# Spare TensorE matmuls around the first stages of a three-layer feature-crossing tower

**Trace summary.** The page is one execution under the profiler, slowest core; times in us unless marked ns, Lnnn a source line. Parts: engine busy times, 40 slices in busy tenths (PEclk is TensorE's granted clock), DMA queues, the critical chain, the costliest instruction groups (busy, mean ns, idle before and its releaser), DMA issues. The chain is left out here.

```text
span 345.1 us, 6193 instructions
## 1 busy us (share of the span) xinstructions
PE 290.9 (84%) x2512; PEld 185.2 (54%) x2512; DVE 276.7 (80%) x160; ACT 149.6 (43%) x397; POOL 273.1 (79%) x166
## 2 busy tenths in 40 slices
PE   0004848999999999999999999999999999979985
PEld 0002525655555556666565666665656567556654
DVE  0014919999999999799999999799999985498830
ACT  1003172737273636437272729154545455280412
POOL 4777878899899897895989887977989995958930
PEclk9999696999999999999999999999999999999999
DMA  7486979596958394939476767649394920840000
GB/s 210 96 298 247 378 230 385 205 398 217 344 200 328 112 383 129 402 111 331 180 273 256 281 256 279 265 152 372 99 378 152 391 79 19 322 198 1 2 0 2
DMA packets 21807, 77.30 MB, mean 224 GB/s; under 512 B 4145, under 2 KB 11185, under 8 KB 13458
## 3 DMA queue, kind: packets, MB, share of 16 engines
q1 hardware_dynamic: 16018, 73.47, 55.8%
q0 software_dynamic: 4096, 1.06, 2.8%
q10 hardware_dynamic: 1664, 2.36, 2.4%
HBM read 74.78 MB, written 2.10 MB: 223 GB/s over the span
## 5 line engine op out<-in xcount | busy, mean ns | idle before, releaser
L290 DVE TENSOR_TENSOR z<-ps_x,wide 128x2048 f32<-128x2048 f32 x111 | 248.3, 2282 | 41.2 <-DMA wide<-x_rows 24.0
L444 PE MATMUL ps_y<-z,w 128*64 128x256 f32 x1776 | 211.7, 390 | 46.4 <-DVE z L290 46.1
L444 PEld LDWEIGHTS ps_y<-z,w 128*64 128x64 f32 x1776 | 128.1, 140 | 122.1 <-issue 49.8
L234 POOL TENSOR_TENSOR z_own<-x_copy,wide 128x2048 f32<-128x2048 f32 x33 | 150.5, 4566 | 19.1 <-PE ps_y L444 10.2
L219 POOL DMA_INDIRECT x<-in_tables_dram,idx x128 | 122.0, 953 | 35.3 <-issue 34.3
L322 ACT ACTIVATE ps_x<-ps_y 64x256 f32<-64x256 f32 x128 | 45.7, 357 | 117.0 <-PE ps_y L444 114.3
L444 PE MATMUL ps_y<-z_own,w 128*64 128x256 f32 x528 | 62.1, 379 | 0.0
L322 ACT ACTIVATE x_copy<-ps_y 64x256 f32<-64x256 f32 x128 | 48.5, 379 | 3.2
L444 PEld LDWEIGHTS ps_y<-z_own,w 128*64 128x64 f32 x528 | 38.1, 137 | 18.9
L322 ACT ACTIVATE x<-ps_y 64x256 f32<-64x256 f32 x32 | 12.2, 380 | 44.6 <-PE ps_y L444 44.2
L322 ACT ACTIVATE both<-ps_y 64x256 f32<-64x256 f32 x64 | 24.2, 379 | 1.6
(11 more groups left out here) (12 smaller groups left out, 18.1 us busy)
## 6 DMA issues: line engine op xcount, KB each, us to landing
wide<-x_rows SPq DMA_DIRECT2D x64, 1024.0 KB, 8.8
base<-x_rows SPq DMA_DIRECT2D x16, 256.0 KB, 2.9
x<-in_tables_dram,idx POOLq DMA_INDIRECT x128, 4.5
x_rows<-x SPq DMA_DIRECT2D x16, 128.0 KB, 1.8
w<-in_w_dram ACTq DMA_DIRECT2D x1, 1024.0 KB, 7.7
top<-in_W_top_dram ACTq DMA_DIRECT2D x1, 512.0 KB, 8.0
top1a<-in_W_top_dram ACTq DMA_DIRECT2D x1, 256.0 KB, 7.0
w<-in_w_pairs_dram ACTq DMA_DIRECT2D x1, 160.0 KB, 2.6
```

Of the source, the lines that this page charges most:

```text
L234: nc.gpsimd.tensor_tensor(z_own[:, n % OWN_SLOTS], one[:].unsqueeze(1).broadcast_to([P, 4, PW]), wide[part % WIDE_SLOTS][:, 4 * g:4 * g + ...
L290: nc.vector.tensor_tensor(z[:, n % ZSLOTS], one.unsqueeze(1).broadcast_to([P, 4, PW]), wide[part % WIDE_SLOTS][:, a:b, :], ALU.mult).then_ ...
L444: mm = nc.tensor.matmul(ps_y[K * c:K * c + K, bank, 0:HALF], weights, moving[:, c * HALF:(c + 1) * HALF], start=t == 0, stop=t == total - 1)
```

**Old kernel.**

| what | before |
|---|---|
| median of three runs (range) | 347.77 us (346.95 to 347.94) |
| the profiled execution: its time, its span | 346.86 us, 345.1 us |
| busy over the span: PE, DVE, POOL, ACT | 290.9, 276.7, 273.1, 149.6 us |
| mean granted TensorE clock (share of full speed) | 0.979 |
| busy from 66 to 100 us: PE, DVE, POOL | 32.64, 33.41, 30.40 us of 34.00 |
| busy from 260 to 300 us: PE, DVE, POOL | 38.56, 31.25, 34.31 us of 40.00 |
| the four `wide` loads of part 1 begin to be issued | 33.89 us |
| the four `wide` loads of part 2 begin to be issued | 49.11 us |
| relu of the first two stages that VectorE needs starts (ACT) | 31.42 us, 45.09 us |
| first relu of (layer 0, part 1) starts (ACT) | 49.03 us |
| VectorE starts (layer 1, part 1) | 50.62 us |
| VectorE ends the first product of (layer 0, part 2) | 60.10 us |

**Task.**

```python
e = jnp.stack([tbl_0[ids[:, 0]], ..., tbl_31[ids[:, 31]]], axis=1)   # (512, 32, 16)
x0 = xk = e
outs = []
for W in (W0, W1, W2):
    xk = jax.nn.relu(jnp.einsum('bmd,bhd,mhk->bkd', x0, xk, W))
    outs.append(jnp.sum(xk, axis=2))
z = jnp.concatenate(outs, axis=1)
h = jnp.concatenate([z, dense_ctx], axis=1)
h = jnp.maximum(h @ W_top1 + b_top1, 0.0)
h = jnp.maximum(h @ W_top2 + b_top2, 0.0)
y = h @ W_top3
```

**Change tried.** TensorE now waits for `x0_ready` (ScalarE's copy of the first `base`) as well as for `w0_ready`, and then runs 8 pairs of matmuls on layer-0 weights into the bank `ps_mlp`, ahead of the first stage. It runs 7 more pairs behind stage 0, which is (layer 0, part 0), and 7 behind stage 2, which is (layer 0, part 1). Nothing reads their results; a pair covers both column halves, as the pairs of a stage do.

```diff
+SPARE_FIRST, SPARE = 8, {0: 7, 2: 7}
...
+            def spare(pairs):
+
+                for _ in range(pairs):
+                    for c in range(2):
+                        nc.tensor.matmul(ps_mlp[K * c:K * c + K, 0:HALF], w0[:, 0],
+                                         w0[:].rearrange("p t k -> p (t k)")[:, 0:HALF], start=True, stop=True)
+
             pe.wait_ge(w0_ready, 1)
+            pe.wait_ge(x0_ready, 1)
+            spare(SPARE_FIRST)
             for n, (layer, part) in enumerate(STAGES):
...
                     mm.then_inc(z_used, 1)
+                spare(SPARE.get(n, 0))
```

**Predicted.** The first 55 us were taken as one chain of TensorE, ScalarE's relu and VectorE; about 3.6 us gained there, cut to 2.3 us by part 2's transfer, should reach the end: 345.5 us, range 344.0 to 347.2.

**Outcome.** The edit saved 1.0% of the run time.

| | before | changed |
|---|---|---|
| median of six runs each (range) | 347.36 us (345.05 to 347.99) | 343.49 us (342.48 to 346.23) |
| ratio, 95% interval | | 0.9899, 0.9858 to 0.9940 |
| the profiled execution: its time, its span | 346.86, 345.1 us | 346.23, 344.4 us |
| mean granted TensorE clock of the profiled execution | 0.979 | 0.986 |

The change makes the kernel about 1.0% faster, some 3.5 us by the ratio, with an interval of 0.6 to 1.4%. Beside the experiments the kernel before took 346.47 to 346.69 us (medians of 19 to 25 runs), so its first three runs, 347.77 us, were on the high side.

What follows compares the result with a forecast made beforehand.

Steps and rivals of the forecast that it cites:

- the spare matmuls fill TensorE's idle time and lift its clock: Before stages 0, 1 and 3: eight pairs end near 27 us, stage 0 gains 1.7 us, stage 1 stays fast.
- VectorE would begin (layer 1, part 1) at 47.0 us: After stage 1, whose end comes about 3.6 us earlier, VectorE starts (layer 1, part 1) at 47.0 instead of 50.6 us.
- part 2's transfer cuts the early gain: Part 2's wide tiles land near 55.5 us, so VectorE's first product of (layer 0, part 2) moves only from 57.8 to 55.5.
- the gain then lasts to the end because VectorE has no gaps: From that product on VectorE is busy nearly without a gap (33.41 of 34 us), so 2.3 us should reach the end.
- Transfers do not hang on TensorE here: Early wide-tile transfers: part 1's landed at 40.29 us, 6.4 us after issue, so part 2's should land near 55.5 us.
- later bounds that swallow gain: Later in the kernel, GpSimd's gathers or TensorE at 260 us could swallow the gain; no separate chance given.

**Why the prediction was wrong.**

The forecast was 345.5 us, a gain of 2.3 us, with a range of 344.0 to 347.2 us; the measured medians are 347.36 and 343.49 us, a ratio of 0.9899 or about 3.5 us. The direction held, the size did not. The main cause of the outcome is two gains that add up: in the two profiled executions VectorE ran 1.95 us ahead after the first stages, thanks to TensorE's clock, and won another 1.25 us at the last part's transfer, which a shifted instruction fetch let come sooner (its wait there fell from 2.87 to 1.60 us): 3.20 us in all.

- That the spare matmuls fill TensorE's idle time and lift its clock: right. The forecast had the first eight pairs end near 27 us, and they were done 0.74 us before the z at 27.1 us; the first group of stage 0 took 1.95 instead of 3.34 us; the granted clock from 35 to 40 us went from 0.50 to 1.00. That they ended in time was partly luck: in five traces with these eight pairs they took 5.00 to 6.64 us, and in two of them the first group of stage 0 began late for it, by 0.5 us with these eight pairs alone and by 0.9 us with 12 tiny pairs added ahead of all. With all spare matmuls cut from 256 to 16 columns the first group of stage 0 took 3.68 us, and VectorE began (layer 1, part 1) at 50.57 us as before (50.62), so it is the work of these matmuls that counts.
- That VectorE would begin (layer 1, part 1) at 47.0 us: right within 0.5 us (47.48).
- That part 2's transfer cuts the early gain, as it lands near 55.5 us: right as a mechanism, off in size. It began to be issued 0.76 us later than before (49.87 against 49.11 us), took 6.6 us and released VectorE at 56.46 us, 1.35 us ahead of before instead of 2.3. That 1.90 us of gain passed on is due to a gap of 0.47 us behind it, which only the kernel before has. With the first eight pairs alone the cut showed again: a wait of 1.75 us, and 1.08 us passed on.
- That the gain then lasts to the end because VectorE has no gaps: right. 1.90 us at 68 us was 1.95 us at 284.5 us.
- "Transfers do not hang on TensorE here": this step failed. TensorE's own instructions come by DMA too, and one of these fetches held back a late transfer. Before, one packet of 0.02 MB on the instruction queue, due at TensorE's instruction 4,182, came at 289.2 us, just as the last gathered table rows were landing. They landed 2.54 us after GpSimd had done with them, and VectorE then waited 2.87 us for the last part. The 176 added instructions moved that packet to 276.6 us; the landing took 1.35 us, and the wait was 1.60 us. With no clock gained at all, 22 tiny pairs of matmuls in an idle stretch at 5 us (176 instructions as well) brought the landing to 1.36 us and the kernel to a ratio of 0.9932 (0.9904 to 0.9959), while the added wait alone, without any matmul, left the landing at 2.79 us and the time at 1.0014 (0.9981 to 1.0046) of before. With 11 and 12 tiny pairs added to the changed kernel, the next packet fell on the gather again and the landing rose to 2.14 and 1.87 us; with 11 the stretch from VectorE's start of (layer 1, part 14) to the last relu took 47.8 us, against 48.5 us before and 46.6 to 47.2 us in the five kernels whose packet came 2 us or more ahead of the gather's end.
- The range, 344.0 to 347.2 us, allowed for later bounds that swallow gain, and for none that gives more. The late wait was in the profile of before (2.9 us, once) and was left out of the sum; that it could shrink was not asked. The range was also laid around three runs of 347.77 us, where later medians of the same kernel were near 346.6.

What stays open is the exact split. The two profiled executions give 1.9 us to the clock and 1.3 us to the fetch. But VectorE's start of (layer 1, part 14) lay between 283.8 and 286.8 us in four traces with all spare pairs at full width and between 285.7 and 288.4 us in five with none at full width, so one pair of traces fixes the clock's part only to about a microsecond. The medians of the kernels with one of the two alone have intervals of about plus or minus 1 us, and with the last gathers moved out of the way the spare matmuls changed the median by only 0.6 us, with four runs. Why a packet of instructions holds back a gather stays open too: no row here names the DMA engine that carried either.

The profiled execution of the changed kernel is itself a trap: at 346.23 us it looks like no gain, because its final MLP ran at half clock (3.78 instead of 2.05 us for its second layer). Five of six timed runs did not have that.

**What to carry to other kernels.**

Spare matmuls pay where TensorE is idle just before work on the path and where its clock is seen to fall; size them so that they end before the data come, with room for their length to vary (5.00 to 6.64 us for the same eight pairs here), and look for the next transfer that cuts the gain. A change that adds instructions also moves every later instruction fetch of that engine, so when a gain does not add up, compare the landings of small, late transfers and where the packets of the instruction queue fall. And a wait in the sum of the kernel before deserves a line in the forecast even when the change does not touch it.

**What the runs showed of the hardware that was not expected.**

- One packet of 0.02 MB of instructions lengthened the landing of an 8 KB gather from 1.34 to 1.50 us (seven kernels where none was near, among them the two with the last gathers moved) to 2.54 and 2.79 us.
- Once the clock was up, idle stretches of 1.67 us ahead of stage 2 and 0.90 us ahead of stage 3 in the changed kernel did not lower it, while 4.0 us ahead of stage 1 with the first eight pairs alone did. The length of the idle stretch does not decide alone: 2.53 us ahead of stage 3 with only the pairs behind the stages did not lower the clock, and 2.46 us with 12 tiny pairs added to the change was followed by a group at half clock (16 records in 3.54 us). The two levels, 1.2 and 2.4 GHz, are those that the Trainium skill names on "TensorE: Matmul & The Clock Gate", section "Part 1: The HAM clock gate (the "warmup" mystery)". The trace agrees: 16 such records took 3.68 us at one (stage 0 with the pairs of 16 columns) and 1.95 us at the other.
- The final MLP, with TensorE mostly waiting for ScalarE, lost the clock in some executions and not in others: its second layer took 3.78 us in three of the eleven traces and 2.05 us in the other eight.
